# First graph layer rewritten as A times a precomputed hidden matrix, with the second normalisation inside its last block

**Profiler page.** The page is one execution under the profiler, slowest core; times in us unless marked ns, Lnnn a source line. Parts: engine busy times, 40 slices in busy tenths (PEclk is TensorE's granted clock), DMA queues, the critical chain, the costliest instruction groups (busy, mean ns, idle before and its releaser), DMA issues.

```text
span 2616.7 us, 46131 instructions
## 1 busy us (share of the span) xinstructions
PE 2495.7 (95%) x12326; PEld 1243.2 (48%) x12326; DVE 1953.4 (75%) x2856; ACT 1246.3 (48%) x1837; POOL 206.4 (8%) x206
## 2 busy tenths in 40 slices
PE   4899898859999999999999999999999999999997
PEld 1344346824444444444444444444444444444786
DVE  8998777558668766688666787677867777667774
ACT  5433344645445544455444554444544544444563
POOL 4104500300000000000000000000000000000000
PEclk8999998579999999999999999999999999999999
DMA  5443334420003000121001210022000210001000
GB/s 205 166 155 105 105 116 139 159 102 4 4 24 92 33 4 4 40 76 37 0 4 56 61 36 4 0 79 70 4 4 16 80 52 3 2 12 47 25 2 9
DMA packets 73560, 139.86 MB, mean 53 GB/s; under 512 B 4347, under 2 KB 11773, under 8 KB 72828
## 3 DMA queue, kind: packets, MB, share of 16 engines
q1 hardware_dynamic: 73468, 138.89, 16.5%
HBM read 125.17 MB, written 13.70 MB: 53 GB/s over the span
## 4 chain that ended last, share of the span: by engine, by line
PE 78%; issue 0%; DVE 0%; ACT 0%; POOLq 0%; POOL 0%
PE z_ps L1222 67%; PE o_ps L1246 10%; PE c_ps L1237 1%; DVE t_reg L1129 0%; ACT x_reg L1016 0%; DVE x_reg L1117 0%; DVE hl_reg L1095 0%; DVE ao_reg L1169 0%; DVE z_reg L1145 0%; ACT z_reg L1052 0%; POOLq L986 0%; POOL ticks L987 0%; POOLq L987 0%; POOLq L705 0%
## 5 line engine op out<-in xcount | busy, mean ns | idle before, releaser
L1222 PE MATMUL z_ps<-hl_reg,h_reg 128*128 (+2 forms) x8736 | 1759.7, 364 | 30.9 <-DVE hl_reg L1095 30.9
L1222 PEld LDWEIGHTS z_ps<-hl_reg,h_reg 128*128 (+1 forms) x8736 | 854.6, 98 | 932.6 <-DVE hl_reg L1095 31.3
L1040 ACT ACTIVATE hl_reg<-t_reg (+2 forms) x364 | 361.8, 994 | 734.2 <-DVE t_reg L1129 385.4
L1095 DVE TENSOR_TENSOR hl_reg<-t_reg,hl_reg (+2 forms) x364 | 417.6, 1147 | 229.7 <-ACT hl_reg L1040 223.6
L1025 ACT ACTIVATE t_reg<-ring_reg,vv 128x512 f32 (+3 forms) x728 | 526.4, 770 | 85.2 <-DVE ao_reg L1110 63.9
L1129 DVE SCALAR_TENSOR_TENSOR t_reg<-t_reg,vv,x_reg (+3 forms) x728 | 510.4, 743 | 13.7 <-issue 7.8
L1110 DVE TENSOR_TENSOR ao_reg<-ao_reg,t_reg 128x1024 f32<-128x1024 f32 (+1 forms) x336 | 383.8, 1142 | 0.0
L602 PE MATMUL z_ps<-t_reg,h_reg 128*128 (+2 forms) x1456 | 311.0, 375 | 52.1 <-DVE t_reg L384 45.7
L1246 PE MATMUL o_ps<-w_reg,z_reg 128*128 128x512 f16 x1248 | 273.9, 379 | 0.6 <-DVE z_reg L1145 0.6
L602 PEld LDWEIGHTS z_ps<-t_reg,h_reg 128*128 (+1 forms) x1456 | 144.8, 100 | 217.3 <-issue 62.8
L538 ACT ACTIVATE hl_reg<-t_reg 128x512 f16 (+3 forms) x182 | 107.6, 592 | 195.4 <-DVE t_reg L384 195.0
(11 more groups left out here) (106 smaller groups left out, 759.1 us busy)
## 6 DMA issues: line engine op xcount, KB each, us to landing
ring_reg<-adjT_in SPq DMA_DIRECT2D x78, 512.0 KB, 3.8
x_reg<-adjT_in SPq DMA_DIRECT2D x78, 512.0 KB, 3.7
t_reg<-x_in SPq DMA_DIRECT2D x13, 512.0 KB, 4.3
x_dram<-x_reg SPq DMA_DIRECT2D x13, 512.0 KB, 4.6
ring_reg<-rows_dram SPq DMA_DIRECT2D x24, 256.0 KB, 3.4
ao_reg<-x_dram SPq DMA_DIRECT2D x6, 1024.0 KB, 5.6
out_dram<-ao_reg SPq DMA_DIRECT2D x6, 1024.0 KB
w_reg<-W_in SPq DMA_DIRECT2D x5, 1024.0 KB, 8.1
```

What stands on the lines that cost most here:

```text
L1040: nc.scalar.activation(hl_ring[:, g % HL_RING, 0, :, 0:W], t_ring[:, g % T_RING, :, 0:W], ACT.Copy).then_inc(hi_ready, 1)
L1095: nc.vector.tensor_tensor(hl_ring[:, g % HL_RING, 1, :, 0:W], t_ring[:, g % T_RING, :, 0:W], hl_ring[:, g % HL_RING, 0, :, 0:W], ALU.subtr ...
L1222: mm = nc.tensor.matmul(z_ps[:, k, 0:W], hk[hs], hl_ring[:, r, ps, u, 0:W], start=first and u == 0 and n == 0, stop=last and u == 1 and n ...
```

**Old kernel.**

| what | value |
|---|---|
| time, median of 3 (lowest to highest) | 2618.03 us (2617.92 to 2619.28) |
| profiled execution, time and span | 2618.63 us, 2616.7 us |
| TensorE matmul busy | 2495.7 us (95%), 12326 instructions |
| TensorE weight load busy | 1243.2 us (48%) |
| VectorE busy | 1953.4 us (75%) |
| ScalarE busy | 1246.3 us (48%) |
| GpSimd busy | 206.4 us (8%) |
| mean granted TensorE clock | 0.97 |
| moved by DMA | 139.86 MB, mean 53 GB/s |
| chain that ended last | TensorE 78% of the span: line 1222 67%, line 1246 10%, line 1237 1% |
| VectorE per 128x512 piece, mean: 0/1 (L384), maximum (L389), count (L393) | 537, 701, 460 ns |

**Task.**

```python
h = jnp.maximum(_layernorm(x, axis=-1), 0.0)
hidden = h @ W0 + b0                      # _L0_gnn_ref
A = (adj != 0); deg = jnp.sum(A, axis=0)
x = x + A @ hidden / deg[:, None]
h = jnp.maximum(_layernorm(x, axis=-1), 0.0)
ht = (h @ W1).reshape(N, 4, 512)          # _L1_gnn_ref, four heads
e = leaky_relu(src[:, :, None] + dst[:, None, :], 0.01) + adj   # src, dst: ht times a
x = x + mean over heads of softmax(e) @ ht
```

**Modification.** Hidden = h W0 + b0 is now computed first, for all 26 tiles: each tile is transposed on TensorE, split into f16 halves, multiplied by W0 in 12 matmuls, and hidden is split again. Then the first layer is A times hidden with the 0/1 tiles stationary and hidden (512 columns) moving, the 256-wide block first; the ring of 0/1 pairs has 10 places in place of 2, the running count is gone, and blocks are accumulated in alternate PSUM banks. W1 is split by ScalarE and VectorE during this stage, with a second load of W1, and no longer by GpSimd. The second block is merged into the first: x1, its normalisation, transposes and scores begin on TensorE after the eighth pair of the last block, VectorE splits the normalised tiles in place of GpSimd, and the first loads of the attention layer's adjacency are issued between the stores of x1. In the attention layer only the layout of h changes (its two halves lie tile by tile).

```diff
...
 ADJ_RING = 4
-SEAM_SLOT = 1
-A_RING = 2
+A_RING = 10
 T_RING = 3
 HL_RING = 3
...
+        order = [FULL] + list(range(FULL))
+        NA = NB * PAIRS
+        LAST0 = NA - PAIRS
...
+        def acc0(n, it):
+
+            if n % 2 == 0:
+                return z_ps[:, it]
+            return o_ps[:, it] if it < 3 else c_ps[:]
...
+                def load_adj(g):
+                    n, p = divmod(g, PAIRS)
+                    W = width(order[n])
+                    if g >= ADJ_RING:
+                        sp.wait_ge(adj_done, g - ADJ_RING + 1)
+                    sp.dma_start(adj_ring[:, g % ADJ_RING, :, 0:W],
+                                 adj_t[:, 2 * p:2 * p + 2, order[n] * BW:order[n] * BW + W]
+                                 ).then_inc(adj_in[g % ADJ_RING], 16)
...
+                for g in range(NA):
+                    load_adj(g)
+                    if g == PAIRS - 1:
+                        sp.wait_ge(hid_ps, NT)
+                        sp.wait_ge(hid_lo, NT)
+                        for k in range(KT):
+                            load_w1(k, w_raw[:, k], w_in[k])
...
+                def load_x1_pair(i):
+                    s = (NA + i) % ADJ_RING
+                    if i < ADJ_RING:
+                        sp.wait_ge(adj_done, NA + i - ADJ_RING + 1)
+                    else:
+                        sp.wait_ge(x1_out[s], 16 * (i // ADJ_RING))
+                        sp.wait_ge(st1_ready, 2 * (i - ADJ_RING + 1))
+                    p = pairs1[i]
+                    sp.dma_start(x_ring[:, s], x_t[:, 2 * p:2 * p + 2, :]).then_inc(xr_in[s], 16)
...
+                    load_x1_pair(i)
+                for i in range(PAIRS):
+                    store_x1(i)
+                    if i >= 1 and i + ADJ_RING - 1 < PAIRS:
+                        load_x1_pair(i + ADJ_RING - 1)
+                    if i >= 2:
+                        sp.wait_ge(a_pe, LAST0 + i - 1)
+                        load_e(sp, 0, i - 2)
...
-                    k, h = n // H, n % H
-                    if n > 0:
-                        pool.wait_ge(w_step, 3 * n)
-                    nc.gpsimd.tensor_scalar(w_scaled, w_raw[:, k, h], wsc[:], None, ALU.mult).then_inc(w_step, 1)
-                    pool.wait_ge(w_step, 3 * n + 1)
-                    nc.gpsimd.tensor_copy(w16[:, k, h, 0], w_scaled).then_inc(w_step, 1)
-                    pool.wait_ge(w_step, 3 * n + 2)
-                    nc.gpsimd.tensor_tensor(w16[:, k, h, 1], w_scaled, w16[:, k, h, 0],
-                                            ALU.subtract).then_inc(w_step, 1)
...
-                def pair(b, p, slot, turn):
+                def awork(g):
+
...
+                    if g >= A_RING:
+                        dve.wait_ge(a_pe, g - A_RING + 1)
+                        dve.wait_ge(a_act, 2 * (g - A_RING + 1))
+                    nc.vector.tensor_scalar(a_ring[g % A_RING][:, :, 0:W], adj_ring[:, s, :, 0:W], 0.0, None,
+                                            ALU.not_equal).then_inc(a_ready, 1)
+                    if g >= 1:
+                        dve.wait_ge(adj_done, g)
+                    cols = adj_max[:, b * BW:b * BW + W]
+                    nc.vector.tensor_tensor(cols, cols, adj_ring[:, s, 0, 0:W], ALU.max).then_inc(mx_half, 1)
+                    dve.wait_ge(mx_half, g + 1)
+                    nc.vector.tensor_tensor(cols, cols, adj_ring[:, s, 1, 0:W], ALU.max).then_inc(adj_done, 1)
...
+                def w1_split(k):
+                    dve.wait_ge(w_hi, k + 1)
+                    nc.vector.scalar_tensor_tensor(out=w16[:, k, :, 1], in0=w_again, scalar=wsc[:],
+                                                   in1=w16[:, k, :, 0], op0=ALU.mult,
+                                                   op1=ALU.subtract).then_inc(w_lo, 1)
+
...
+                def hidden_sum(t):
+                    dve.wait_ge(hid_ps, t + 1)
+                    if t >= 4:
+                        dve.wait_ge(hid_lo, t - 3)
+                    h = hid32[:, t % 4]
...
+                def hidden_lo(t):
+                    dve.wait_ge(hid_hi, t + 1)
+                    nc.vector.tensor_tensor(hid16[:, t, 1], hid32[:, t % 4], hid16[:, t, 0],
+                                            ALU.subtract).then_inc(hid_lo, 1)
...
-                def pair(b, p, first=False, last=False, evacuated=None):
-                    W = width(b)
-                    g = b * PAIRS + p
-                    if isinstance(b, int) and b == 0:
-                        pe.wait_ge(h0_lo, p + 1)
-                    pe.wait_ge(a_ready, g * 2 + 2)
-                    for k in range(KT):
-                        if evacuated is not None:
-                            pe.wait_ge(s0_lo, evacuated * KT + k + 1)
-                        for u in range(2):
-                            for s in range(2):
-                                mm = nc.tensor.matmul(
-                                    z_ps[:, k, 0:W], h16[:, s, p * 2 + u, k * P:(k + 1) * P],
-                                    a_ring[:, g % A_RING, u, 0:W], start=first and u == 0 and s == 0,
-                                    stop=last and u == 1 and s == 1)
-                        if k == KT - 1:
-                            mm.then_inc(a_pe, 1)
-                        elif last:
-                            mm.then_inc(s0_bank, 1)
...
+                def split1(j):
+                    p = pairs1[j]
+                    dve.wait_ge(hi1_done, j + 1)
+                    nc.vector.tensor_tensor(h16[:, 2 * p:2 * p + 2, 1], ln1_stage[:, j % 2],
+                                            h16[:, 2 * p:2 * p + 2, 0], ALU.subtract).then_inc(st1_split, 1)
+
...
+                def hidden(t):
+                    if t == 0:
+                        pe.wait_ge(s_w0lo, 1)
+                    pe.wait_ge(ht_lo, t + 1)
+                    if t >= 2:
+                        pe.wait_ge(hid_sum, t - 1)
+                    bank = o_ps[:, 2] if t % 2 == 0 else c_ps[:]
+                    for k in range(KT):
+                        for m, (hs, ws) in enumerate(((0, 0), (0, 1), (1, 0))):
+                            mm = nc.tensor.matmul(bank, ht0[:, t % 3, hs, k], w0_16[:, ws, k],
+                                                  start=k == 0 and m == 0, stop=k == KT - 1 and m == 2)
+                    mm.then_inc(hid_ps, 1)
...
+                    if t < NT:
+                        transpose0(t)
+                    if t >= 2:
+                        hidden(t - 2)
+
+                def pair(g):
+                    n, p = divmod(g, PAIRS)
+                    its = width(order[n]) // P
+                    pe.wait_ge(a_ready, g + 1)
+                    if n == 0:
+                        pe.wait_ge(hid_lo, 2 * p + 2)
+                    if n >= 2 and p == 0:
+                        pe.wait_ge(o_sb, o_count(n - 1))
+                    a = a_ring[g % A_RING]
+                    for it in range(its):
+                        for u in range(2):
+                            for s in range(2):
+                                mm = nc.tensor.matmul(acc0(n, it), a[:, u, it * P:(it + 1) * P],
+                                                      hid16[:, 2 * p + u, s], start=p == 0 and u == 0 and s == 0,
+                                                      stop=p == PAIRS - 1 and u == 1 and s == 1)
+                        if it == its - 1:
+                            mm.then_inc(a_pe, 1)
...
+                def ln1_tile(i):
+                    transpose1(i)
+                    if i > 0:
+                        scores(i - 1)
+
+                for g in range(LAST0):
...
+                    pair(g)
...
+                next1 = 0
+                for p in range(PAIRS):
+                    pair(LAST0 + p)
+                    if p == LN1_FIRST - 2:
+                        pe.wait_ge(o_sb, o_count(NB - 1))
+                        pe.wait_ge(adj_done, LAST0)
+                        transpose_max(late_max[0], o_ps[:, 2])
+                    if p >= LN1_FIRST:
+                        ln1_tile(next1)
...
+                        transpose_max(late_max[1], o_ps[:, 2])
+                for i in range(next1, NT):
...
@@ -1217,7 +1260,8 @@
                         if before is not None:
                             pe.wait_ge(z_lo, before * KT + k + 1)
                         for u in range(2):
-                            hk = [h16[:, s, p * 2 + u, k * P:(k + 1) * P] for s in range(2)]
+                            hk = [h16[:, bass.ds(p * 2 + u, 1), s, k * P:(k + 1) * P].rearrange("p o i -> p (o i)")
+                                  for s in range(2)]
                             for n, (hs, ps) in enumerate(((0, 0), (0, 1), (1, 0))):
                                 mm = nc.tensor.matmul(z_ps[:, k, 0:W], hk[hs], hl_ring[:, r, ps, u, 0:W],
...
```

More of the change, by code:

```diff
@@ L49 @@
 WS = 2.0 ** 15
-SS = 2.0 ** -12
-COEF0 = 1.0 / (SS * HS * WS)
+SH = 2.0 ** -20
+COEF0 = 1.0 / (SH * HS * WS)
 COEF = 1.0 / (ZS * HS * WS * H)
@@ L162, in gnn_kernel @@
```

(180 more changed lines are left out.)

761 lines of the change are left out of this document (311 added, 450 removed).

**Effect.** The edit saved 1.8% of the run time.

The changed kernel took 2573.05 us (median, 2570.19 to 2573.61), against 2618.61 us before: a ratio of 0.9824, with a 95% interval of 0.9807 to 0.9841. It is faster by 45.6 us. The profiled execution took 2572.89 us, and its span is 2571.2 us.

The account below looks back on a forecast made before the run. TensorE was taken to bound the old first layer and attention. A times hidden to 427 us, tail to 479 and 24 us more put attention near 503 us, a gain of 52; with its 2061 us kept, 2566 us, between 2542 and 2596.

Parts of the forecast that it names:

- The attention layer stays: Attention layer, 555.5 to 2616.7 us before: its work is unchanged and TensorE almost always busy, so its 2061 us stay.
- Hidden in 116 us, A times hidden to 427 us: First layer: hidden at 3.4 us a tile after 25 us of loads; A times hidden from 116 to 427 us, 436 before.
- VectorE stays under TensorE's pace: A times hidden: VectorE loses the count and stays under TensorE's pace per pair; no size of its own.
- Tail of 52 us: After the last pair: some 20 tiles of transposes and scores at 2.8 us or a little less, 52 us, to 479 us.
- DMA limits the tail: Tail: x, x1 and adjacency, 20 MB at 178 to 208 GB/s, also limit it, about 100 us if little overlapped.
- From the last score to attention, 24 us: Scores to first attention matmul: 38 us before, partly waiting for adjacency that now lands earlier; taken as 24 us.
- The way to end slower: Hidden at half clock with hand-over stalls: 6.8 us a tile, 88 us more, about 2654 us; slower by over 0.2%: chance 0.05.

**Why the prediction was right.**

**The main cause.** The kernel became 45.6 us faster because the stages ahead of the attention layer became shorter. The largest cause that a run shows by itself is that the second normalisation now begins inside the last block of the first layer: with this overlap alone taken away the kernel took 2591.8 us in place of 2573.1, which is 18.7 of the 45.6 us. The time from the last pair of A times hidden to the last score rose from 59.4 to 84.4 us, with 81.4 us before the change; against this the first layer ended 5.9 us earlier without the tiles inside it.

The other 26.8 us are there without the overlap. In the trace of that run 17.4 us of them lie in the first layer (418.5 us in place of 435.9) and 11.7 us between the last score and attention (26.5 in place of 38.2), while the stage between is 3.0 us longer. The first layer is shorter because TensorE waits less, not because it works less: it was busy for 381.2 of 418.5 us, and for 379.3 of 435.9 us before the change. Most of the waiting that is gone lay at the start: in the first 108 us of the old kernel TensorE stood still for 41.4 us, 39.6 of them until VectorE had made the next 0/1 piece, with VectorE busy for 97.6 us; in the first 112.2 us now it stands still for 26.8. What each part of the new first layer (hidden first, the ring of ten, no count) gave of this, no run separates.

**The sum.** The forecast was 7 us too low in all: the first layer ended 2.6 us earlier than forecast, the stage behind it took 7.4 us more, the way from the last score to attention 3.3 us more, and attention 0.9 us less.

**The attention layer stays.** Forecast to keep its 2061 us; it took 2060.1 us.

**Hidden in 116 us, A times hidden to 427 us.** It was forecast that hidden costs about 3.4 us a tile and that A times hidden begins at 116 us and ends at 427 us; it began at 112.2 and ended at 424.4 us, against 435.9 us for the old first layer. A tile of hidden took about 3.2 us. That A times hidden took nearly the 311 us forecast (312.2) is partly luck. Its matmuls were put at 297 us; at the 3.45 us that 16 of them take in the trace, the 1352 cost 292. The 14 us added for the loads of W1 and for six tiles between the pairs were short by about as much: with these loads spread the kernel took 2560.5 us, so they alone cost 12.6 us, and the tiles cost 5.9 us, by which the last pair ended earlier without them.

**VectorE stays under TensorE's pace.** It was forecast that VectorE, without the running count, needs less time for a pair than TensorE. Right, and it matters more than the forecast let see. Without the count VectorE was busy for 233 of 312 us in this stage. With one more maximum per pair on VectorE, 0.69 us, the kernel took 2612.0 us, 39 us more. This shows that the new first layer lives on VectorE's room; it doesn't show that the removed count alone made the first layer shorter, for the count was not put back in its old place.

**Tail of 52 us.** The tail is the stage from the last pair to the last score. Forecast were some 20 tiles of transposes and scores at 2.8 us or a little less, put at 52 us (20 times 2.8 would be 56), and nothing for waits. The tail took 59.4 us. TensorE was busy for 52.7 of them, near the forecast; what the forecast had put at nothing are the 6.7 us in which TensorE stood still between groups of tiles, mostly waiting for ScalarE, and ScalarE for VectorE. In the middle a tile took 2.45 us at a granted clock of 0.50. That TensorE's work sets the pace was right: with one of four score matmuls per tile the last score came 9.9 us earlier, 6.4 of them in the tail, with DMA as busy as ever.

**DMA limits the tail.** The forecast said that 20 MB, at 178 to 208 GB/s about 100 us if little overlapped, also limit it. They did not set its pace: from 430 to 464 us 278 GB/s were moved, and less work for TensorE alone shortened the stage.

**From the last score to attention, 24 us.** The size was near (27.3 us, 38.2 before), the mechanism half right. The forecast let the start of attention wait for adjacency that now lands earlier. The loads do matter, but by when SyncE's queue has issued them: the new kernel did not wait for them to land, for with the same loads attention could start 9 us earlier (see below). In both kernels GpSimd's first tick, the small instruction that starts the attention layer, came about 10 us after the queue's last issue, and the queue was done 19.6 us after the last score before the change and 7.7 us after it now. With eight adjacency loads put back behind the first row of scores attention began 4.9 us later and the kernel took 2578.1 us, so about 5 of the 10.9 us gained here come from the order of the queue. Another 3.6 us go back to the all-reduce, which came 3.7 us after its input before the change and 0.1 us after it now; this rests on the two traces alone, and some 2 us are left open.

Some 9 of the 10 us between the queue and the tick are GpSimd's, and the forecast did not have them: with one small instruction put behind the all-reduce, and the same loads, the first tick came at 493.1 us in place of 502.1 and the kernel took 2563.2 us, 9.9 us less. In the trace before the tick came as late after the queue (9.7 us), so this is no part of the gain.

**The way to end slower** was that TensorE runs hidden at half clock, for 88 us more. It ran at a granted clock of 1.00 up to 112 us, with 85 us busy.

**What to carry to other kernels.**

When a serial stage follows a block that one engine bounds, start it inside that block, a tile at a time; here this was worth 18.7 us, though it made the block itself end 5.9 us later. A wait in front of a matmul is read from the queue too: large loads that are not urgent, put ahead of the next operand in the same queue, show as that operand's wait. Before a wait is put down to data, look whether the engine that passes on the signal could run at all.

**What the runs showed of the hardware.**

GpSimd's first ordinary instruction after an all-reduce came late, with nothing in the profile that it waited for. In the new kernel the first tick starts 8.99 us after the last step of its queue that the chain of waits shows; the instruction put behind the all-reduce came after 7.04 us. In the old kernel a tensor_tensor at 75.3 us came 6.78 us after an all-reduce, though the same instruction had run ten times before. The Trainium skill says (GPSIMD Engine Reference, 2.1 Instruction dispatch) that the first call to a freshly loaded kernel pays a load of its code of about 6 us that no instruction in the profile shows. These traces agree in kind, with 6.8, 7.0 and 9.0 us; but in the old kernel it was no first call, and that GpSimd loads code here is not shown.

The other way there are only traces. The last all-reduce of the old kernel came 8.1 us after an ordinary instruction and 3.7 us after its input; the first one of the new kernel 9.5 us after an ordinary instruction and 3.3 us after its input. The last one of the new kernel, where GpSimd's last instruction was another all-reduce, came 0.1 us after its input; so did the first one of the old kernel, whose input came 9.9 us after the last ordinary instruction.

TensorE's clock fell in the tail though it was busy: 52.7 of 59.4 us at a mean granted clock of 0.54. It was 1.00 until 428 us and 0.50, the lower of its two levels (1.2 of 2.4 GHz), from 429 us on; since the last pair at 424.4 us TensorE had done only transposes and matmuls of 8 columns, and had stood still for 0.5 us. With these alone it stayed at 0.50 while busy for 32.7 of the 34 us from 430 to 464. Hidden, which mixes the same transposes with matmuls of 512 columns, ran at 1.00.
